# Second attention: first row operands loaded in the projection stage, row maxima 1.44 iterations ahead

**Trace summary.** One profiled execution on the slowest core, in us unless ns is written; L12 is line 12 of the kernel. 1 busy time (PEld: TensorE's weight loads), 2 busy tenths in 40 slices (PEclk: granted clock), 3 DMA queues, 4 the chain that ended last, 5 costly groups with the idle time before them and its releaser, 6 DMA issues. The chain is left out here.

```text
span 2108.2 us, 43018 instructions
## 1 busy us (share of the span) xinstructions
PE 1887.1 (90%) x15254; PEld 1171.8 (56%) x15254; DVE 1434.9 (68%) x3231; ACT 1044.2 (50%) x1456; POOL 490.7 (23%) x439
## 2 busy tenths in 40 slices
PE   5799999989579999999998975999977999579999
PEld 3454545466224444444445544777755989557776
DVE  5477777664377888888845456788856554667787
ACT  2488888743404655655675334333445431523333
POOL 1100000002300000000000020566646215036666
PEclk9899999999858999999999996999988999779999
DMA  4300000000232242233300010000000000000000
GB/s 118 85 23 18 20 22 15 10 1 1 79 54 45 44 57 47 42 56 48 52 17 2 1 43 1 1 1 1 1 12 1 1 1 2 1 1 11 11 11 11
DMA packets 47417, 51.10 MB, mean 24 GB/s; under 512 B 12284, under 2 KB 30860, under 8 KB 47252
## 3 DMA queue, kind: packets, MB, share of 16 engines
q1 hardware_dynamic: 44336, 47.31, 11.5%
q10 hardware_dynamic: 2964, 2.28, 0.4%
HBM read 37.63 MB, written 11.93 MB: 24 GB/s over the span
## 5 line engine op out<-in xcount | busy, mean ns | idle before, releaser
L1329 ACT ACTIVATE attn2s_Pr<-attn2s_scores 128x1024 f32<-128x1024 f32 x288 | 282.4, 1022 | 177.7 <-PE attn2s_scores L1217 120.2
L1896 POOL TENSOR_TENSOR X<-X,moe_part 128x512 f32<-128x512 f32 x252 | 320.0, 1270 | 213.8 <-DVE moe_part L1848 213.5
L1371 DVE TENSOR_REDUCE attn2s_top<-attn2s_rows 128x1 f32<-128x512 f32 (+3 forms) x640 | 298.3, 525 | 54.4 <-PE attn2s_rows L1236 52.9
L1761 PEld LDWEIGHTS moe_y<-experts_w2T,moe_glu 128*128 128x128 f32 x2048 | 268.0, 192 | 120.7 <-issue 117.6
L749 ACT ACTIVATE attn0s_Pr<-attn0s_scores 128x1024 f32<-128x1024 f32 x288 | 277.6, 1024 | 42.3 <-PE attn0s_scores L682 36.8
L1816 ACT ACTIVATE moe_glu<-moe_limited 128x512 f32<-128x512 f32 x256 | 160.9, 629 | 263.5 <-DVE moe_limited L1839 263.5
L1752 PE MATMUL moe_h<-XnT,experts_w1T 128*128 128x512 f32 x512 | 267.0, 604 | 22.5 <-PEq L54 22.5
L1761 PE MATMUL moe_y<-experts_w2T,moe_glu 128*128 128x128 f32 x2048 | 269.2, 275 | 0.0
L1839 DVE TENSOR_SCALAR moe_limited<-moe_h,experts_b 128x512 f32<-128x512 f32 x256 | 192.1, 750 | 65.2 <-PE moe_h L1752 64.3
L682 PE MATMUL attn0s_scores<-attn_Q,attn_K 32*128 32x128 f32 (+3 forms) x2304 | 193.9, 410 | 12.3 <-ACTq L738 9.9
L1848 DVE TENSOR_TENSOR moe_part<-moe_y,routes 128x512 f32<-128x512 f32 x256 | 176.9, 691 | 33.4 <-PE moe_y L1761 0.8
(11 more groups left out here) (360 smaller groups left out, 2620.6 us busy)
## 6 DMA issues: line engine op xcount, KB each, us to landing
attn2s_Qm<-attn_qc SPq DMA_DIRECT2D x144, 64.0 KB
attn2s_Q<-attn_qc SPq DMA_DIRECT2D x144, 64.0 KB
attn_Q<-attn_q SPq DMA_DIRECT2D x64, 48.0 KB
attn_qc<-attn2p_parts SPq DMA_DIRECT2D x8, 384.0 KB
attn2s_Km<-attn_kc SPq DMA_DIRECT2D x144, 16.0 KB
attn2s_K<-attn_kc SPq DMA_DIRECT2D x144, 16.0 KB
X<-in_L_attn_a_x_dram SPq DMA_DIRECT2D x8, 256.0 KB, 4.3
attn_q<-attn0p_outq SPq DMA_DIRECT2D x8, 256.0 KB
```

Source lines behind the costliest of these rows:

```text
L1329: act.activation(Pr[:, (NB * u + i) % NPR, 2 * h:2 * h + 2, :], scores[:, h, :, :], ACT.Exp, scale=scale).then_inc(s_exp, 1)
L1371: ins = dve.reduce_max(top[:, j, qb, kb // 4 + 1:kb // 4 + 2], rows[:, c % NR, at:end], AX_X)
L1761: mm = pe.matmul(y[:, n % RING, i, :], glu[:, n % RING, i * P:(i + 1) * P], EX.w2T[:, e, :], start=True, stop=True)
L1896: pool.tensor_tensor(xt, xt, part[:, n % RING, :, :], ALU.add).then_inc(s_sum, 1)
```

**Starting point.**

| | us |
|---|---|
| time, median of 3 (lowest, highest) | 2116.15 (2110.64, 2117.76) |
| the profiled execution's own time | 2110.06 |
| its span | 2108.2 |
| PE busy, whole span | 1887.1 (90%) |
| DVE busy | 1434.9 (68%) |
| ACT busy | 1044.2 (50%) |

**Computes.**

```python
latent = x @ Wc_down
q = (latent @ Wq_up).reshape(Bsz, Tlen, N_HEAD, HEAD_DIM)
kv = latent @ Wkv_up
k, v = (kv[..., :HEAD_DIM], kv[..., HEAD_DIM:])
att = jnp.einsum('bthd,bsd->bhts', q, k) * scale
att = jnp.where(causal[None, None], att, -jnp.inf)
att = jax.nn.softmax(att, axis=-1)
y = jnp.einsum('bhts,bsd->bthd', att, v).reshape(Bsz, Tlen, C)
return y @ Wc_proj
```

**Patch.** The buffers of the rows' operands move out of the stage, and the projection loads their first iteration, a third after each of its groups 4, 5 and 6, each time after the stores issued so far have landed. The attention stage then makes all rows of iteration 0, but only 16 of the 36 units of iteration 1, and issues the loads of Q and K and the round trip of the maxima ahead of the rows' operands. Iteration i makes the last 20 units of i + 1, turns those maxima, and makes the first 16 units of i + 2.

```diff
--- before.py
+++ after.py
@@ -961,7 +961,7 @@
         project_out(nc, f"{name}o", X, XnT, OT, C, W['W_O'])
 
 
-def project_b(nc, name, XnT, C, W, scratch, V):
+def project_b(nc, name, XnT, C, W, scratch, V, Qm, Km, load_part):
 
     with Stage(nc, name) as st:
         wd = st.sb("wd", [P, LAT_B])
@@ -986,6 +986,7 @@
         s_p2 = st.sem("part2")
         s_p3 = st.sem("part3")
         s_out = [st.sem("out0"), st.sem("out1")]
+        s_load = st.sem("load")
         NOUT = 1 + PARTS
         rows = (P, DH)
         banks = (p_q, p_k)
@@ -1007,8 +1008,13 @@
                 for i in range(PARTS):
                     keys = parts[0:DH, u, 1, i, :].rearrange("e (o t) -> e o t", o=1).to_broadcast([DH, HG, GW])
                     sp.dma_start(scratch.kc[i, its, :, cols].rearrange("g e t -> e g t"), keys).then_inc(s_out[u], 16)
+                if 4 <= g < 4 + PARTS:
+                    for v in range(2):
+                        sp.wait_ge(s_out[v], 16 * NOUT)
+                    load_part(sp, Qm, Km, 0, 0, s_load, g - 4)
             for u in range(2):
                 sp.wait_ge(s_out[u], 16 * NOUT * (NG // 2))
+            sp.wait_ge(s_load, 16 * 2 * PAIRS)
 
         @block.gpsimd
         def _(pool):
@@ -1101,17 +1107,16 @@
              [(2, 1), (4, 0), (4, 1)], [(5, 0)], [(6, 0)], [(7, 0)], [(8, 0)]]
 LAST_SUM = [max(p for p in range(NB) for q, _ in SUM_ORDER[p] if q == i) for i in range(NB)]
 LOW_SUMS = 3
+EARLY_ROWS = 16
 SUM_LAG = 1
 
 
-def attend_shared(nc, name, V, OT, C, scale, load, nload, mx):
+def attend_shared(nc, name, V, OT, C, scale, load, nload, mx, Qm, Km):
 
 
     with Stage(nc, name) as st:
         Q = st.sb("Q", [QC + PARTS, 2, 4, S], BF16)
         K = st.sb("K", [QC + PARTS, 2, 1, S], BF16)
-        Qm = st.sb("Qm", [QC, 2, 4, S], BF16)
-        Km = st.sb("Km", [QC, 2, 1, S], BF16)
         NPR = 6
         Pr = st.sb("Pr", [P, NPR, 4, GW])
         Vs = st.sb("Vs", [P, 2, TB, 32])
@@ -1162,18 +1167,18 @@
 
             def iteration(r, u, rows_too=True):
                 it = r * 2 + u
+                sp.wait_ge(s_scores, it * (2 * NB) + SC0)
+                send_and_load(it + 1, 1 - u)
                 if rows_too:
                     sp.wait_ge(s_rows, it * NUNIT + 2 * NUNIT)
                     load_rows(it + 3, 1 - u)
-                sp.wait_ge(s_scores, it * (2 * NB) + SC0)
-                send_and_load(it + 1, 1 - u)
-
-            load_rows(0, 0)
+
+            sp.sem_inc(s_loadm[0], nload * 16)
             load_rows(1, 1)
+            sp.wait_ge(s_ones, 1)
+            send_and_load(0, 0)
             sp.wait_ge(s_rows, NUNIT)
             load_rows(2, 0)
-            sp.wait_ge(s_ones, 1)
-            send_and_load(0, 0)
             with sp.Fori(0, LAST - 1) as r:
                 iteration(r, 0)
                 iteration(r, 1)
@@ -1268,18 +1273,25 @@
             def loads(r, u):
                 pe.wait_ge(s_load[u], (nload + 1) * 16 * (r + 1))
 
-            def iteration(r, u, final=False, rows_too=True):
+            def iteration(r, u, final=False, early_too=True):
                 it = r * 2 + u
-                units = iter(range(NUNIT if rows_too else 0))
+                late = [] if final else list(range(EARLY_ROWS, NUNIT))
+                early = list(range(EARLY_ROWS)) if early_too else []
+                turned = [final]
 
                 def some_rows(n):
                     for _ in range(n):
-                        c = next(units, None)
-                        if c == 0:
-                            pe.wait_ge(s_loadm[u], nload * 16 * (r + 2))
-                        if c == NR - 1:
-                            turned_is_read(it + 1)
-                        if c is not None:
+                        if late:
+                            make_rows(it + 1, 1 - u, late.pop(0))
+                        elif not turned[0] and (not early or early[0] == NR - 1):
+                            turn(it + 1)
+                            turned[0] = True
+                        elif early:
+                            c = early.pop(0)
+                            if c == 0:
+                                pe.wait_ge(s_loadm[u], nload * 16 * (r + 2))
+                            if c == NR - 1:
+                                turned_is_read(it + 1)
                             make_rows(it + 2, u, c)
 
                 for p in range(NB):
@@ -1294,21 +1306,23 @@
                     if scored:
                         make_scores(*ahead, 1)
                     some_rows(1)
-                    if p == 0 and not final:
-                        turn(it + 1)
                     sum_values(it, u, p, some_rows)
                     some_rows(2 if len(SUM_ORDER[p]) == 1 else 1)
                 some_rows(NUNIT)
+                assert turned[0] and not late and not early
 
             pe.sem_inc(s_scores, SC0)
             pe.sem_inc(s_sum, SU0)
-            for it in range(2):
-                pe.wait_ge(s_loadm[it], nload * 16)
-                if it:
-                    turn(0)
-                    turned_is_read(0)
-                for c in range(NUNIT):
-                    make_rows(it, it, c)
+            pe.wait_ge(s_loadm[0], nload * 16)
+            for c in range(NUNIT):
+                make_rows(0, 0, c)
+            pe.wait_ge(s_loadm[1], nload * 16)
+            for c in range(NR - 1):
+                make_rows(1, 1, c)
+            turn(0)
+            turned_is_read(0)
+            for c in range(NR - 1, EARLY_ROWS):
+                make_rows(1, 1, c)
             loads(0, 0)
             for i in range(SUM_LAG):
                 for h in range(2):
@@ -1316,8 +1330,8 @@
             with pe.Fori(0, LAST) as r:
                 iteration(r, 0)
                 iteration(r, 1)
-            iteration(LAST, 0, rows_too=False)
-            iteration(LAST, 1, final=True, rows_too=False)
+            iteration(LAST, 0, early_too=False)
+            iteration(LAST, 1, final=True, early_too=False)
 
         @block.scalar
         def _(act):
@@ -1390,18 +1404,21 @@
 
             def iteration(r, u):
                 it = r * 2 + u
+                maxima(it + 1, UNITS[EARLY_ROWS:])
                 maxima(it + 2, UNITS[0:NR - 1])
                 dve.wait_ge(s_mx, it * 16 + 16)
                 split(it + 1)
-                maxima(it + 2, UNITS[NR - 1:])
+                maxima(it + 2, UNITS[NR - 1:EARLY_ROWS])
 
             dve.sem_inc(s_read, NR)
             maxima(0, UNITS)
+            maxima(1, UNITS[0:NR - 1])
             split(0)
-            maxima(1, UNITS)
+            maxima(1, UNITS[NR - 1:EARLY_ROWS])
             with dve.Fori(0, LAST) as r:
                 iteration(r, 0)
                 iteration(r, 1)
+            maxima(ITS - 1, UNITS[EARLY_ROWS:])
             dve.wait_ge(s_mx, 16 * (ITS - 1))
             split(ITS - 1)
 
@@ -1411,19 +1428,24 @@
     scratch = Scratch(nc, name, shared=True)
     with ExitStack() as ctx:
         V = ctx.enter_context(nc.sbuf_tensor(f"{name}_V", [P, ITS, TB, DH], F32))
-        project_b(nc, f"{name}p", XnT, C, W, scratch, V)
+        Qm = ctx.enter_context(nc.sbuf_tensor(f"{name}_Qm", [QC, 2, 4, S], BF16))
+        Km = ctx.enter_context(nc.sbuf_tensor(f"{name}_Km", [QC, 2, 1, S], BF16))
+
+        def load_part(sp, Q, K, it, u, sem, i):
+            one = bass.ds(it, 1)
+            qc = scratch.qc[i, one, :, :].squeeze(0).rearrange("(j d) t -> d j t", d=DH)
+            for m in range(PARTS):
+                a = (i * PARTS + m) * DH
+                sp.dma_start(Q[a:a + DH, u, :, :], qc).then_inc(sem, 16)
+                sp.dma_start(K[a:a + DH, u, 0, :], scratch.kc[m, one, :, :].squeeze(0)).then_inc(sem, 16)
 
         def load(sp, Q, K, it, u, sem):
-            one = bass.ds(it, 1)
             for i in range(PARTS):
-                qc = scratch.qc[i, one, :, :].squeeze(0).rearrange("(j d) t -> d j t", d=DH)
-                for m in range(PARTS):
-                    a = (i * PARTS + m) * DH
-                    sp.dma_start(Q[a:a + DH, u, :, :], qc).then_inc(sem, 16)
-                    sp.dma_start(K[a:a + DH, u, 0, :], scratch.kc[m, one, :, :].squeeze(0)).then_inc(sem, 16)
-
+                load_part(sp, Q, K, it, u, sem, i)
+
+        project_b(nc, f"{name}p", XnT, C, W, scratch, V, Qm, Km, load_part)
         OT = ctx.enter_context(nc.sbuf_tensor(f"{name}_OT", [P, ITS, S], F32))
-        attend_shared(nc, f"{name}s", V, OT, C, float(DH ** -0.5), load, 2 * PAIRS, scratch.mx)
+        attend_shared(nc, f"{name}s", V, OT, C, float(DH ** -0.5), load, 2 * PAIRS, scratch.mx, Qm, Km)
         project_out(nc, f"{name}o", X, XnT, OT, C, W['Wc_proj'])
 
 
```

**Predicted.** TensorE was taken to set the pace inside the second attention's loop, VectorE in the stretch ahead of it. The terms -3.5 - 12 + 5.5 = -10 us gave 2106 us, between 2097 and 2116.

**After the run.** Run time went down by 0.71%.

| | before | with the change |
|---|---|---|
| time, median of 12 | 2116.14 us | 2098.68 us |
| lowest to highest | 2110.64 to 2119.79 | 2092.94 to 2110.29 |
| span of the profiled execution | 2108.2 us | 2096.9 us |

The ratio is 0.9929, 95% interval 0.9911 to 0.9947: 15 us faster, 11 to 19. The same two kernels in further executions gave 0.9934 (0.9910 to 0.9958). The times with the change are spread over 17 us, those of before over 9 us.

The account below looks back on a forecast made before the run.

Parts of the forecast that it names:

- The early load keeps 3.5 of 11 us: Projection and start of attention: early loading removes an 11.0 us wait; three turns of loads return 7.5, some 3.5 kept.
- 20 units fewer ahead of the loop, 12 us: Ahead of the attention loop: 20 of the second iteration's 36 row-maximum units leave, about 12 us less on VectorE.
- The 20 units cost 5.5 us in the last iteration but one: Last iteration but one: it gets 20 units on TensorE, at most 6.6 us, estimated 5.5 with the overlap.
- Loop iterations as before: Attention loop: each iteration still makes 36 units, so its time was to stay unchanged.
- The strongest way to a slower kernel: Ninth block: maxima reloaded late, 1.5 us wait in 14 iterations, +21 us, giving 2127 us; chance of slower 0.09.
- the three terms: Whole kernel: -3.5 us from loading early, -12 ahead of the loop, +5.5 in the last iteration but one.

**Why the prediction was right, and where its sum was off.**

The prediction was 2106 us, 10 faster; the median is 2098.68 us, and the ratio to the kernel before 0.9929 (0.9911 to 0.9947), 15 us faster. **The cause is two gains ahead of the attention loop, of which part is given back in its last iterations.** The first row operands are there when the stage begins, which with the early load alone is worth 8.5 us (ratio 0.9960, interval 0.9948 to 0.9973). And 20 of 72 units of row maxima left the stretch in which VectorE sets the pace: from the first row matmul to the first score matmul it takes 36.1 us instead of 49.1. With that part of the change alone, the loads put back, the kernel was 4 us faster (0.9981, 0.9965 to 0.9996); in its profile 13.7 us come off ahead of the loop and 2.8 in it, 6.3 go back at the end and 4.9 in a first iteration that ran mostly at half clock. The two add up to 12.5 us, within the interval of the whole, 11 to 19.

- *The early load keeps 3.5 of 11 us: the queue waits three times for stores before it issues loads, and each turn delays the projection by 2.5 us.* This is the step that failed, in its reason and in its size. The queue doesn't wait. The count it asks for is that of the stores of groups 0 and 1, landed long before, and with the load alone the first load of a turn is issued 0.1 us after the last store. A turn costs the queue its six issues, 7.1 us for all three, and most of that fits into 6.6 us in which the queue had been idle between stores. The last store of the projection was issued 28.75 us after the first instead of 25.64, 3.1 us later and not 7.5. The rows start 0.4 us after the stage instead of 11.0, and the stage 3.2 us later: 10.6 less 3.2 is 7.4, beside the 8.5 measured. That a price of about 2.5 us a turn is close to what the queue spends on one is luck.
- *20 units fewer ahead of the loop, 12 us.* Right: 13.0 us in the profile of the change, 13.7 with this part alone. The reasoning from the maxima's cost on VectorE (0.67 us a unit) against TensorE's (at most 0.33 us a matmul) is what carries it.
- *The 20 units cost 5.5 us in the last iteration but one, where there were none.* Right for the work, 4.4 us for the units (20 x 0.22) and 0.70 us of wait for their maxima: where nothing else happened, in the kernel with extra matmuls ahead of the loop, the last two iterations took 5.0 us longer. Otherwise they took 8.2 us longer in one profile of the change, 6.7 in another and 6.3 with this part alone. What the sum left out is the round trip of the maxima through DRAM. Without row units behind it, it has less time there than in the loop: 3.9 us from the store to the point at which TensorE has nothing left but the block that needs the maxima, against 5.8. These lines of the timeline of the changed kernel show it:

```profile
1079.32 0.28 PE L1249 MATMUL attn2s_rows<-c_ident,attn2s_M 128*32 128x128 f32 x1 [0.70 <-DVE attn2s_M L1390]
...
1081.39 0.33 SPq L1163 DMA_DIRECT2D attn_mx<-attn2s_parts  x1
...
1084.58 0.25 SPq L1166 DMA_DIRECT2D attn2s_Q<-attn_mx  x1
...
1086.72 0.57 PE L1214 MATMUL attn2s_scores<-attn2s_Q,attn2s_K 75*128 75x512 bf16 x1 [1.46 <-DMA attn2s_Q<-attn_mx]
1087.09 0.63 PE L1216 MATMUL attn2s_scores<-c_neg_kq_b,c_ident_b 128*128 128x512 bf16 x1
1087.52 0.63 PE L1214 MATMUL attn2s_scores<-attn2s_Q,attn2s_K 75*128 75x512 bf16 x1
```

  TensorE waits 1.46 us for the reload, and the eight matmuls behind it run at half clock, 0.43 us apart instead of 0.22: 1.7 us more. With 4.4 and 0.70 that is 8.3. The second profile of the change has a wait of 1.58 us and full clock behind it, which makes 6.7. But the shorter time alone gives no wait. With the extra matmuls ahead of the loop the time is the same, 3.8 us, and there the store was followed by its reload after 1.49 us, as in the loop, and not after 3.19 as above:

```profile
1075.38 0.33 SPq L1163 DMA_DIRECT2D attn_mx<-attn2s_parts  x1
1076.87 0.25 SPq L1166 DMA_DIRECT2D attn2s_Q<-attn_mx  x1
...
1079.19 0.39 PE L1214 MATMUL attn2s_scores<-attn2s_Q,attn2s_K 75*128 75x512 bf16 x1
```

  The wait came in the three profiles in which the store took 2.9 to 3.3 us. Why it did is open. With the maxima turned four units sooner there was no wait and the last two iterations took 4.3 us less, but the store took 1.48 us there too, so that run doesn't part the two.
- *Loop iterations as before.* Nearly: 31.06 us instead of 31.27, -2.8 us over 13. TensorE waited 13.1 us before for the turned maxima to be read, in 15 iterations, and 8.2 us now. I had taken these waits for equal. By my reading of the code it is because the sums of a block now stand between the maxima and their turn; that isn't shown.
- *The strongest way to a slower kernel: the reloaded maxima come too late for the ninth block.* It did not happen in the loop, where the queue was empty as assumed. But it was close: turned four units later, TensorE waited 0.86 to 1.38 us in each loop iteration, and the kernel took 2126.06 us, slower than before (1.0056, 1.0036 to 1.0076). It did happen once, in the last iteration but one.
- *The range, 2097 to 2116 us.* It held the median; the twelve times reach from 2093 to 2110. The prediction took no account of TensorE's clock, which is why one profile can't be read as the gain. Twice a profile of this kernel had a first iteration of 35 us, and three variants with the same work in it, or nearly, one of 41.8 to 41.9 us: in those the granted clock stayed at half for most of 20 us of the loop.

With what the profiles show in place of the three terms (the end as in the first profile of the change), and the loop's 2.8 us, the sum is -7.4 - 13.0 + 8.2 - 2.8 = -15.0 us, beside the 15 measured. The direction was no luck, since each of the two gains shows by itself. That the sums agree to a tenth is, for neither the end nor TensorE's clock is the same in every profile.

What stays open: what spreads the times of one kernel over 20 us. Both profiles of the change have the clock back at the same place, so that it varies there from one execution to the next is not shown. Extra matmuls ahead of the loop brought it back before the loop in the one profile taken, but the times (0.9900, 0.9864 to 0.9936) don't part that kernel from the change itself (0.9934, 0.9910 to 0.9958). That half clock somewhere makes the spread is argued from the mean clock (0.946 at 2092 us, 0.935 at 2113 us), not shown.

**What to carry to other kernels.**

Work that is cheaper on the busy engine than on its helper belongs where the busy engine is the limit: ahead of the loop a unit cost 0.65 us of VectorE's pace (13.0 us for 20), at the end 0.22 us of TensorE's. When a result is needed later through a round trip, count what stands between its producer and its consumer in every iteration, the last ones too, where the work that covered it is missing. Before pricing a wait in an issuing queue, read which count it asks for: here it was reached long before. What transfers put between others cost is their time on the queue, less the time in which the queue was idle (7.1 us of issues made a stage 3.1 us longer).

**What the runs showed of the hardware.**

- An issue of one of these loads from SyncE's queue took 0.29 to 0.63 us, 0.30 us most often; 18 of them took 7.1 us.
- TensorE's clock can stay at half although the engine is busy nearly all the time: 5.75, 6.00 and 6.00 of 6 us in the windows from 628 to 646 us with only the units moved, at 0.50, 0.50 and 0.72. In the kernel with the change it was at 1.00 in the windows from 628 us on. The Trainium skill, "TensorE: Matmul & The Clock Gate", section "What's actually happening", says that the clock is set by how busy the array has been, and that the point of its return varies from run to run. No run here shows the second for one kernel: both profiles of the change have it in the same place. On the first, busy time as the profile gives it did not tell when the clock would return. A part of that busy time is a matter of the profile, which models the ends of matmuls.
- The half clock goes with 6.7 us in one iteration (41.9 against 35.2), about half of what moving the units brought ahead of the loop.
- The same store of 24 KB was followed by its reload after 1.49 us in the loop with the change, and after 5.0 to 9.3 us in 13 of the 16 iterations of the kernel before, where loads were ahead of it in the queue. In the last iteration but one it took 2.9 to 3.3 us in three profiles with the units moved and 1.5 in three others, at the same share of the transfer engines (0.07 and 0.08). No run shows why.
